# A four-layer graph network: two of eight heads weighed by ScalarE in the typed sweeps, and the last layer written as one pipeline over pairs of blocks

**Profile.** The page is one execution under the profiler, slowest core; times in us unless marked ns, Lnnn a source line. Parts: engine busy times, 40 slices in busy tenths (PEclk is TensorE's granted clock), DMA queues, the critical chain, the costliest instruction groups (busy, mean ns, idle before and its releaser), DMA issues. The chain is left out here.

```text
span 7091.9 us, 113718 instructions
## 1 busy us (share of the span) xinstructions
PE 5426.7 (77%) x25450; PEld 4251.7 (60%) x25451; DVE 4765.4 (67%) x12594; ACT 2779.0 (39%) x9159; POOL 3694.8 (52%) x3860
## 2 busy tenths in 40 slices
PE   5886577769995698757777987777987777867675
PEld 4664466648884477645555775555865555734464
DVE  7664467647776566647999559998659997733314
ACT  0111266636663355434444334443334442300035
POOL 3776377727662477515665007663026662377720
PEclk9999999979997577678999999999989998966678
DMA  1000345536663355537777227776147774033330
GB/s 34 3 3 15 88 151 150 143 102 188 186 186 69 111 159 159 114 103 224 234 233 199 66 83 243 234 233 153 63 138 237 235 234 104 16 97 105 104 51 18
DMA packets 453630, 933.97 MB, mean 132 GB/s; under 512 B 109900, under 2 KB 207110, under 8 KB 453126
## 3 DMA queue, kind: packets, MB, share of 16 engines
q0 software_dynamic: 209536, 582.56, 31.1%
q1 hardware_dynamic: 239520, 346.64, 14.8%
q10 hardware_dynamic: 4326, 2.03, 0.1%
HBM read 789.17 MB, written 141.76 MB: 131 GB/s over the span
## 5 line engine op out<-in xcount | busy, mean ns | idle before, releaser
L1098 PE MATMUL bank<-arena,onehots 128*128 128x264 f32 (+3 forms) x6496 | 1971.1, 434 | 256.1 <-DMA arena<-tab_l,slot_src 119.4
L1075 PE MATMUL bank<-arena,spreads 128*128 x5568 | 1487.2, 376 | 574.1 <-DVE raw L1284 329.7
L1098 PEld LDWEIGHTS bank<-arena,onehots 128*128 128x128 f32 x6496 | 1307.2, 219 | 629.1 <-issue 202.7
L1030 POOL DMA_INDIRECT arena<-tab_l,slot_typed x1392 | 1322.7, 950 | 648.3 <-issue 284.6
L1075 PEld LDWEIGHTS bank<-arena,spreads 128*128 128x128 f32 x5568 | 1005.2, 210 | 921.9 <-issue 827.8
L1030 POOL DMA_INDIRECT arena<-tab_l,slot_src x928 | 886.7, 955 | 475.9 <-issue 256.6
L886 ACT ACTIVATE onehots<-iota_row,slot_loc 128x128 f32<-128x128 f32 x1856 | 641.1, 392 | 894.6 <-PE bank L1098 876.2
L1301 DVE TENSOR_TENSOR acc<-acc,bank 128x264 f32 (+3 forms) x1624 | 654.2, 403 | 442.5 <-PE bank L1098 433.0
L1204 DVE TENSOR_TENSOR arena<-arena,bank 128x512 f32<-128x512 f32 x928 | 629.5, 679 | 150.4 <-PE bank L1098 85.0
L1030 POOL DMA_INDIRECT arena<-tab_l0b,slot_src x464 | 458.4, 988 | 312.5 <-issue 130.7
L1030 POOL DMA_INDIRECT arena<-tab_l0a,slot_src x464 | 458.6, 988 | 277.9 <-issue 125.0
(11 more groups left out here) (376 smaller groups left out, 8028.5 us busy)
## 6 DMA issues: line engine op xcount, KB each, us to landing
spreads<-spread_dram SPq DMA_DIRECT2D x580, 256.0 KB
tab_l<-arena SPq DMA_DIRECT2D x150, 384.0 KB, 3.3
spread_dram<-spreads SPq DMA_DIRECT2D x116, 256.0 KB
onehot_dram<-onehots SPq DMA_DIRECT2D x58, 512.0 KB, 3.7
onehots<-onehot_dram SPq DMA_DIRECT2D x58, 512.0 KB, 4.2
arena<-tab_l,slot_typed POOLq DMA_INDIRECT x1392
arena<-tab_l,slot_src POOLq DMA_INDIRECT x928
arena<-tab_l0a,slot_src POOLq DMA_INDIRECT x464
```

Of the source, the lines that this page charges most:

```text
L1030: pool.indirect_dma_start(out=rows_sb[:, a, t, half:half + width], out_offset=None, in_=table[:, :], in_offset=bass.IndirectOffsetOnAxis(a ...
L1075: mm = pe.matmul(z[x.k % 2][:, t, 0:cw], spreads[:, x.k, t * P:t * P + P], qtab[:, block_no[w], 0:cw], start=True, stop=not gatv2)
L1098: mm = pe.matmul(sums[x.k % 2], onehots[:, x.a, GT * x.k + t, :], rhs, start=t == 0, stop=t == GT - 1)
```

**Starting point.**

| | before |
|---|---|
| median of 3 runs | 7089.7 us (7088.06 to 7102.75) |
| profiled execution, time | 7093.67 us |
| profiled execution, span | 7091.9 us |
| mean granted TensorE clock | 0.887 of full speed |
| TensorE busy | 5426.7 us (77%) |
| TensorE weight loads | 4251.7 us (60%) |
| VectorE busy | 4765.4 us (67%) |
| ScalarE busy | 2779.0 us (39%) |
| GpSimd busy | 3694.8 us (52%) |
| DMA, mean over the span | 132 GB/s |

**Task.**

```python
# layer 2, each of three steps: w = softmax over the edges of one target, per head
e = jnp.exp(scores - m[dst])
s = jax.ops.segment_sum(e, dst, num_segments=N)
w = e / (s[dst] + 1e-10)
agg = jax.ops.segment_sum(V[src] * w[..., None], dst, num_segments=N)
...
# layer 3
agg = jax.ops.segment_sum(x[src], dst, num_segments=x.shape[0])
h1 = (agg + x) @ W1 + b1                       # 256 -> 1024
mean = jnp.mean(h1, axis=0)
var = jnp.mean(jnp.square(h1 - mean), axis=0)
h1 = jax.nn.relu((h1 - mean) * jax.lax.rsqrt(var + BN_EPS) * gamma + beta)
out = jax.nn.relu(h1 @ W2 + b2)                # 1024 -> 256
x = _layernorm(x + out, axis=-1)
```

**Change tried.** In the hgt sweeps `weigh` on VectorE covers heads 0 to 5, and ScalarE weighs heads 6 and 7 with four copies of 32 lanes a group, each scaled by the power of its slot, ahead of the denominators. GpSimd waits for the denominators too before it fills a place again.

In layer 3 the program blocks behind the sweep become one. The upward products take two blocks at once (256 columns, six banks in turn), TensorE turns the sums straight from `acc`, the statistics of the batch norm are taken from each pair as it is done, and the reciprocal roots come from GpSimd's `pow`. The ReLU of the hidden values is written in place in calls of 256 columns, and the residual, the layer norm and the store go by pairs behind the downward products. The diff, cut: of layer 3 only the new side, and without lines that only move bases.

```diff
@@ -866,6 +866,7 @@
             onehot_read = gatv2 and not first
             oh_dve = (gatv2 and first) or gin
             w_dve = gat or hgt
+            shared = H - 2 if hgt else H
 
             def one_hots(dve, x):
                 if needed(x.g - 2 * BG + 1):
@@ -1023,6 +1024,9 @@
                         if needed(BG * (s - 2) + k + 1):
                             pool.wait_ge(freed.sem, freed.at(BG * (s - 2) + k + 1))
                             pool.sem_inc(tick.sem, 1)
+                            if hgt:
+                                pool.wait_ge(S["denominator_made"].sem, S["denominator_made"].at(BG * (s - 2) + k + 1))
+                                pool.sem_inc(tick.sem, 1)
                             if not gin:
                                 pool.wait_ge(S["raw_made"].sem, S["raw_made"].at(BG * (s - 2) + k + 1))
                                 pool.sem_inc(tick.sem, 1)
@@ -1173,6 +1177,15 @@
                                             .rearrange("p (r c) -> p r c", r=H // 2),
                                             ACT.Copy, scale=powers_sb[:, h * H // 2, GT * x.k + t:GT * x.k + t + 1])
                                 op.then_inc(S["weighted_made"].sem, 1)
+                            if hgt:
+
+                                act.wait_ge(arrived[x.a][x.k].sem, arrived[x.a][x.k].at(32 * (x.use + 1)))
+                                for t in range(GT):
+                                    for h in range(shared, H):
+                                        act.activation(
+                                            wt[:, t, h, 0:C],
+                                            rows_sb[:, x.a, GT * x.k + t, v0 + h * C:v0 + (h + 1) * C], ACT.Copy,
+                                            scale=powers_sb[:, h, GT * x.k + t:GT * x.k + t + 1])
                             act.activation(wt[:, :, :, C],
                                            powers_sb[:, :, GT * x.k:GT * x.k + GT].rearrange("p h t -> p t h"),
                                            ACT.Copy).then_inc(S["denominator_made"].sem, 1)
@@ -1199,10 +1212,10 @@
                         if needed(x.g - 1):
                             dve.wait_ge(S["summed"].sem, S["summed"].at(x.g - 1))
                         wt = lane_split(weighted[:, x.k % 2, :, 0:wc], wc // H)
-                        src = rows_sb[:, x.a, GT * x.k:GT * x.k + GT, v0:v0 + H * C]
-                        p = pat[:, :, GT * x.k:GT * x.k + GT].rearrange("p h t -> p t h")
-                        dve.tensor_tensor(wt[:, :, :, 0:C], lane_split(src, C),
-                                          p.unsqueeze(3).to_broadcast([P, GT, H, C]), ALU.mult)\
+                        src = rows_sb[:, x.a, GT * x.k:GT * x.k + GT, v0:v0 + shared * C]
+                        p = pat[:, 0:shared, GT * x.k:GT * x.k + GT].rearrange("p h t -> p t h")
+                        dve.tensor_tensor(wt[:, :, 0:shared, 0:C], lane_split(src, C),
+                                          p.unsqueeze(3).to_broadcast([P, GT, shared, C]), ALU.mult)\
                            .then_inc(S["weighted_made"].sem, 1)
 
                     def slot_fn(i, w):
@@ -1400,6 +1413,7 @@
                                          "hidden", "hidden_sb", "biased", "stats", "normed", "keys", "keys_sb", "typed", "values")}
         stored = [sig("stored0"), sig("stored1")]
         straight = sig("straight")
+        affine, written = sig("affine"), sig("written")
 
         def sweep(eng, *stages):
 
...
+            part = vecs[:, D:D + 48 * NPAIR].rearrange("p (m c f) -> p m c f", m=8, f=6)
+            mv = sums_flat[:, NP:NP + 16].rearrange("p (m f) -> p m f", f=2)
+            sd, root, sc, bi, minus_halves = [sums_flat[:, NP + 16 + 8 * i:NP + 24 + 8 * i] for i in range(5)]
+            sums = sums_flat[:, NP + 64:NP + 64 + 2 * D].rearrange("p (b c) -> p b c", b=2)
+            xT = spreads[:, 0:4, :].rearrange("p (a k) n -> p a k n", a=2)
+
+            def turned_bank(s):
+                return PS[7 * (s % 2)][:, :].rearrange("p (k n) -> p k n", k=2)
+
+            def unit_bank(u):
+                return PS[1 + u % 6][:, :].rearrange("p (m n) -> p m n", m=2)
 
             with nc.Block() as block:
+                @block.tensor
+                def _(pe):
+                    def turn(s):
+                        if s > 1:
+                            pe.wait_ge(D_["turned_sb"].sem, D_["turned_sb"].at(s - 1))
+                        for b in range(blocks_in(s)):
+                            for k in range(2):
+                                op = pe.transpose(turned_bank(s)[:, k, P * b:P * b + P],
+                                                  acc[:, 2 * s + b, P * k:P * k + P], ident[:, :])
+                        op.then_inc(D_["turned"].sem, 1)
+
+                    turn(0)
+                    for s in range(NPAIR):
+                        if s + 1 < NPAIR:
+                            turn(s + 1)
+                        n = P * blocks_in(s)
+                        pe.wait_ge(D_["turned_sb"].sem, D_["turned_sb"].at(s + 1))
+                        for u in range(4):
+                            if 4 * s + u > 5:
+                                pe.wait_ge(D_["hidden_sb"].sem, D_["hidden_sb"].at(4 * s + u - 5))
+                            for m in (2 * u, 2 * u + 1):
+                                for k in range(2):
+                                    op = pe.matmul(unit_bank(4 * s + u)[:, m % 2, 0:n], w1[:, k, m * P:m * P + P],
+                                                   xT[:, s % 2, k, 0:n], start=k == 0, stop=k == 1)
+                            op.then_inc(D_["hidden"].sem, 1)
+                    for s in range(NPAIR):
+                        pe.wait_ge(D_["act_out"].sem, D_["act_out"].at(s + 1))
+                        if s > 3:
+                            pe.wait_ge(D_["tmp"].sem, D_["tmp"].at(s - 3))
+                        for b in range(blocks_in(s)):
+                            j = 2 * s + b
+                            for m in range(8):
+                                op = pe.matmul(PS[s % 4][:, D * b:D * b + D], hid[m][:, P * j:P * j + P], w2[:, m, :],
+                                               start=m == 0, stop=m == 7)
+                        op.then_inc(D_["product"].sem, 1)
+
+                @block.scalar
+                def _(act):
+                    def copy(s):
+                        n = P * blocks_in(s)
+                        act.wait_ge(D_["turned"].sem, D_["turned"].at(s + 1))
+                        if s > 1:
+                            act.wait_ge(D_["hidden"].sem, D_["hidden"].at(4 * (s - 1)))
+                        act.activation(xT[:, s % 2, :, 0:n], turned_bank(s)[:, :, 0:n], ACT.Copy)\
+                           .then_inc(D_["turned_sb"].sem, 1)
+
+                    copy(0)
+                    for s in range(NPAIR):
+                        if s + 1 < NPAIR:
+                            copy(s + 1)
+                        n = P * blocks_in(s)
+                        for u in range(4):
+                            act.wait_ge(D_["hidden"].sem, D_["hidden"].at(4 * s + u + 1))
+                            for m in (2 * u, 2 * u + 1):
+                                op = act.activation(hid[m][:, 2 * P * s:2 * P * s + n], unit_bank(4 * s + u)[:, m % 2, 0:n],
+                                                    ACT.Identity, bias=cols[:, m:m + 1])
+                            op.then_inc(D_["hidden_sb"].sem, 1)
+                    act.wait_ge(affine.sem, affine.at(1))
+                    for s in range(NPAIR):
+                        at = slice(2 * P * s, 2 * P * s + P * blocks_in(s))
+                        for m in range(8):
+                            op = act.activation(hid[m][:, at], hid[m][:, at], ACT.Relu, bias=bi[:, m:m + 1],
+                                                scale=sc[:, m:m + 1])
+                        op.then_inc(D_["act_out"].sem, 1)
+
+                @block.gpsimd
+                def _(pool):
+                    pool.wait_ge(M["varied"].sem, M["varied"].at(1))
+                    pool.tensor_tensor(root, sd, minus_halves, ALU.pow).then_inc(M["rooted"].sem, 1)
+                    for s in range(NPAIR):
+                        _, _, rs, _, va = norm_parts(s % 2)
+                        pool.wait_ge(M["varied"].sem, M["varied"].at(s + 2))
+                        pool.tensor_tensor(rs, va, minus_half, ALU.pow).then_inc(M["rooted"].sem, 1)
+
                 @block.vector
                 def _(dve):
+                    n = 0
+
+                    def link(op):
+                        nonlocal n
+                        n += 1
+                        op.then_inc(step.sem, 1)
+                        dve.wait_ge(step.sem, step.at(n))
+
+                    for s in range(NPAIR):
+                        dve.wait_ge(D_["hidden_sb"].sem, D_["hidden_sb"].at(4 * s + 4))
                         for m in range(8):
```

(65 more changed lines are left out.)

**Outcome.** The edit saved 2.0% of the run time.

| | before | after |
|---|---|---|
| median | 7088.9 us (8 runs) | 6949.95 us (8 runs, 6945.37 to 6954.4) |
| ratio to before, 95% interval | | 0.9803 [0.9792, 0.9813] |
| profiled execution, span | 7091.9 us | 6947.0 us |
| mean granted TensorE clock | 0.887 | 0.896 |
| VectorE busy | 4765.4 us | 4668.9 us |

What follows compares the result with a forecast made beforehand. VectorE was taken to set the pace of the typed sweeps, busy 175.34 of 180 us. Sweeps 80 plus last layer 59 made 139 us: 7089.7 - 139 = 6951 us; it named 6955 us, range 6915 to 7015.

Steps and rivals of the forecast that it cites:

- The first half: Typed sweeps: 128 lanes leaving VectorE's weighing save 0.13 us a group, 92 us over 3 x 232 groups, 80 taken.
- the second: Last layer: statistics 25, downward products 14, norm and store 15 and upward phase 5 us, together 59 us.
- the four copies: Typed sweeps: ScalarE's four small copies a group take about 0.9 us in a 2.8 us slot, fitting its idle time.
- The lateness that the prediction feared: Sweeps: copies finish after VectorE's weighing, each group grows 0.1 us, 7100 us with the last layer's gain; no chance given.
- the next engine: Typed sweeps: GpSimd's two gathers a group need 2.5 us plus a new wait, close to VectorE's 2.67 us.
- The statistics of the last layer: Last layer: batch statistics that ran alone move under TensorE's upward products, all but the last pair's share, about 25 us.
- The downward products: Last layer: they wait 39.8 us for ScalarE's 128-lane calls; 256-lane calls halve the number and save about 14 us.
- The tail: End of last layer: norm and store, 22 us after the last product, go by pairs, leaving about 7: 15 us.
- The upward products: Last layer: the upward phase gives perhaps 5 us.

**Why the prediction was right, and where its terms were not.**

The prediction named 6955 us with the sum 7089.7 - 139 = 6951 us, and 6949.95 us was measured. The two halves, 80 us for the sweeps and 59 us for the last layer, were measured as 84 us and 59.6 us in the traces. The first half is right for its reason; the second came out right by luck, with one term too large and others too small.

**Main cause, the sweeps.** In the middle of a typed sweep VectorE was busy 97% of the time, before and after the change (175.34 and 175.06 of 180 us), and over the three whole sweeps 95 and 94%. Two of eight heads left its weighing, which fell from 675 to 544 ns in each of 696 groups: 91 us of VectorE. The sweeps became 84.2 us shorter, 92% of it, and with this part of the change alone the kernel took 85.9 us less (ratio 0.9884). The prediction had 92 us and took 80, without naming what would eat the other 12; 7 were lost. From first to last logits the sweeps became 89.0 us shorter, nearly all of the 91. Behind the last logits they became 4.8 us longer (65.5 to 70.3 us), and VectorE waited 41.9 us in all for gathered rows, most of it near the start and the end of a sweep, where it had waited 31.1 us. By the Trainium skill, VectorE: DVE Perf Modes, section "The TRN2 errata", a float32 `tensor_tensor` addition takes (N+151)/0.96 ns, which is 691 ns at 512 and, as an estimate, 557 ns at 384. The weighing, a product with one operand repeated along each head, has 16 and 13 ns less, and the difference between the two sizes, 133 against 131 ns, agrees; the last layer's additions of 512 elements took 691 ns, as the page has it.

**ScalarE's copies cost almost nothing at two heads.** The prediction estimated 0.9 us a group for the four copies, from one of 16 lanes that took 217 ns. A copy of 32 lanes took 307 ns, but each starts before the last one has ended: ScalarE's busy time in a 180 us window rose by 56.8 us when the copies were there (87.91 to 144.71 us), 0.21 us for each of 276, so 0.8 us a group. Leaving the two heads unweighed, with no copies and no wait of GpSimd for them, left the sweeps as long as they were from first to last logits (617 to 619 us each, with or without) and took some 7 us from their ends. The lateness that the prediction feared, 0.1 us in each group and 7100 us in the end, did not come. By the Trainium skill, ScalarE: Activation LUTs, section "What ACT_TABLE_LOAD costs", such a call takes 186 ns + 0.833 ns an element + 93 ns for the pointer operand and overlaps the next by 93 ns: by estimate 306 ns at 32 elements and 213 ns from one to the next. The trace agrees, with 307 ns and 0.21 us.

**The room was nearly used up.** With three heads on ScalarE the ratio to the kernel before was 0.9815, no gain over two (0.9803), and the sweeps were 13 to 16 us longer from first to last logits, though VectorE had another 0.066 us less in a group. ScalarE was then busy 167.87 and VectorE 171.32 of 180 us, and TensorE began to wait for the denominators that ScalarE writes behind its copies (9.1 us of 300, where it had waited 1.0 us in all). That ScalarE's load is the cause is likely, and not shown apart from the hand-overs. The prediction saw GpSimd as the next engine, at 2.5 us for two gathers; at 2.66 us a group it did not set the pace, and the engine that filled up first was ScalarE.

**The statistics of the last layer: right mechanism, slightly small.** The prediction gave 25 us to moving the batch norm's statistics under the upward products. The stretch without a product fell from 35.4 to 6.9 us, 28.5 less. With the statistics put back behind the products the last layer took 30.0 us longer.

**The downward products: this step failed.** The prediction read that TensorE's downward products wait 39.8 us for ScalarE's 128-column ReLU calls, took this for many short waits between products, and gave 14 us to wider calls. The waits view has it as one wait of 39.8 us, the same idle time in which the statistics ran, and so it was counted twice. Between the first ReLU and the last addition TensorE was busy for 91.3 of about 95 us before and the stretch took 94.6 us, against 94.0 us after. With the ReLU in 128-column calls again the time was the changed kernel's (ratio 0.9803) and the last layer 1.2 us longer. The term is worth about 1 us.

**The tail: measured from the wrong point.** The prediction counted the last 22 us and gave 15 us to the norm and store by pairs. Without a product the kernel before ended in 34.4 us, counted from the last addition, since VectorE's 8.3 us of statistics over 25 blocks and some small steps lay ahead of those 22 us; after it was 7.6 us, so 26.8 us went. With the norm over all blocks and the one store put back, the last layer took 26.5 us longer. This term was 12 us too small and the failed one 13 us too large, and they cancelled by luck. The upward products gave 3.3 us where 5 were named.

**What to carry to other kernels.**

Here one engine was busy 97% of the time, and work handed to a half-idle engine came back almost whole (92%), until that engine filled up too: look at the busy time of the window, not at the sum of its lines, which overlap. Measure a sweep both to its last step and to the end of what follows it: a cost that is hidden in the run of a sweep can show where the sweep runs out. An idle time that the profile puts in front of a loop's instruction must be divided by how often it occurred: one wait before the first product belongs to the stage before it, and an estimate must not spend it twice. The length of a tail is read from the last instruction of the engine that had set the pace, not from the start of a convenient window.

**What the hardware showed that was not expected.**

- GpSimd's `pow` over 128x8 values took 1.67 us and over 128x2 values 0.69 to 0.70 us. After the change it stood in the way of the end once in the statistics and once behind the last pair. The square root on ScalarE that it replaced brought a table load of 1.28 us and hand-overs on both sides.
- Narrower ScalarE calls saved little each: the ReLU took 478 ns at 128 columns and 584 ns at 256, so halving the number of calls took ScalarE's time for seven eighths of the hidden values from 69.7 to 45.2 us, with 1.2 us of effect on the last layer.
